# Moving one matmul pass and one Relu behind the neighbouring work in a two-layer interaction network

### What is the reference?

```python
x0 = inputs; h = inputs; finals = []
for i in range(2):
    z = einsum('bhd,bmd->bhmd', h, x0).reshape(batch, H * M, dim)
    out = relu(einsum('bcd,oc->bod', z, Ws[i]) + bs[i][None, :, None])
    if i == 0:
        h = out[:, :64, :]
        finals.append(out[:, 64:, :])
    else:
        finals.append(out)
return sum(concatenate(finals, axis=1), axis=-1)   # (1024, 192)
```

### Which lines change?

The squares' pass of chunk c leaves the end of its own layer 0 group. It is now issued behind the first passes (high parts and floats) of the next group in the order, which is one of layer 1, and ahead of that group's low parts. The first two chunks, which go through the head of the program, are as before. On ScalarE the Relu that makes h for chunk c+1 moves from ahead of the fetch of the field copy and the rounding of group (1,c,1) to behind them.

```diff
@@ ScalarE, body of the loop over c
                 if c > 0:
                     fetch_p(c, 1)
-                if c + 1 < CHUNKS:
-                    relu_h(c + 1)
                 if c + 2 < CHUNKS:
                     fetch_a(c + 2)
                 high((1, c, 1))
+                if c + 1 < CHUNKS:
+                    relu_h(c + 1)
@@ TensorE, end of lows(item)
                 if last:
                     last.then_inc(group_done, 1)
-                if layer == 0:
-                    pe.wait_ge(sq_ready, c - 1)
-                    if c == 2:
-                        pe.wait_ge(wsq_ready, 2)
-                    nc.tensor.matmul(bank(item), wsq[:], sq[:], start=False, stop=True).then_inc(layer0_done, 1)
+
+            def squares_pass(c):
+                pe.wait_ge(sq_ready, c - 1)
+                if c == 2:
+                    pe.wait_ge(wsq_ready, 2)
+                nc.tensor.matmul(bank0(c), wsq[:], sq[:], start=False, stop=True).then_inc(layer0_done, 1)
@@ TensorE, loop over the groups
-            for item in ORDER[2:]:
+            for n, item in enumerate(ORDER[2:], 2):
                 wait_bank(item)
                 floats(item, highs(item))
+                if ORDER[n - 1][0] == 0 and n > 2:
+                    squares_pass(ORDER[n - 1][1])
                 lows(item)
```

### Where does the old version spend its time?

How to read it: one execution, slowest core, us unless ns; L and a number is a source line. 1 busy time by engine, 2 the same in 40 slices (tenths; PEclk the granted TensorE clock), 3 DMA queues, 4 the chain that set the end, 5 groups by cost and what they waited for, 6 DMA issues and landing times.

```text
span 265.8 us, 3076 instructions; the slowest of 8 cores (263.0 to 265.8 us)
## 1 busy us (share of the span) xinstructions
PE 252.3 (95%) x905; PEld 171.0 (64%) x905; DVE 230.3 (87%) x204; ACT 234.5 (88%) x486; POOL 235.0 (88%) x84
## 2 busy tenths in 40 slices
PE   1899889999999999999999999999999999999994
PEld 1344456675866768586776758586775858577772
DVE  1529988899999999999999999999999999988951
ACT  3657999999999989999899999999899999988921
POOL 1452999999999999999999999999999999998980
PEclk9999999999999999999999999999999999999998
DMA  6995518274662728365471838457380746052000
GB/s 141 320 281 200 119 35 205 118 164 192 133 225 63 223 92 183 153 147 208 108 248 33 186 140 176 179 121 239 78 236 42 179 179 152 6 113 55 0 0 10
DMA packets 12593, 37.76 MB, mean 142 GB/s; under 512 B 1440, under 2 KB 2016, under 8 KB 10784
## 3 DMA queue, kind: packets, MB, share of 16 engines
q1 hardware_dynamic: 12272, 37.20, 50.4%
q10 hardware_dynamic: 224, 0.23, 0.4%
q0 software_dynamic: 80, 0.13, 0.3%
HBM read 21.73 MB, written 0.10 MB: 82 GB/s over the span
## 4 chain that ended last, share of the span: by engine, by line
PE 60%; ACT 19%; DVE 11%; issue 5%; DMA 3%; SPq 0%; POOL 0%; ACTq 0%; DVEq 0%
PE out L596 16%; PE out L583 11%; PE out L582 11%; PE out L615 11%; ACT zh L286 7%; DVE z L455 6%; ACT out L304 5%; DMA p_sb<-w 3%; PE out L526 2%; PE out L618 2%; PE out L602 2%; PE out L601 2%; ACT p_ps L316 2%; ACT zh L289 2%; ACT r L322 2%
## 5 line engine op out<-in xcount | busy, mean ns | idle before, releaser
L391 POOL TENSOR_TENSOR zl<-z,zh 128x1536 fp32r<-128x1536 f32 (+2 forms) x70 | 224.0, 3228 | 10.7 <-ACT zh L286 9.4
L455 DVE TENSOR_TENSOR z<-p_ps,q_sb 128x1536 f32<-128x1536 f32 (+1 forms) x63 | 121.6, 1931 | 7.8 <-PE out L596 5.5
L286 ACT ACTIVATE zh<-z 128x1536 fp32r<-128x1536 f32 (+2 forms) x70 | 95.3, 1370 | 8.5 <-DVE z L455 8.5
L582 PE MATMUL out<-zh,w1h 128*128 128x512 f32 x185 | 73.5, 397 | 0.0
L583 PE MATMUL out<-zh,w1l 128*128 128x512 f32 x185 | 73.1, 395 | 0.0
L615 PE MATMUL out<-zl,w1h 128*128 128x512 f32 x185 | 61.4, 439 | 0.7 <-POOL zl L391 0.7
L615 PEld LDWEIGHTS out<-zl,w1h 128*128 128x128 f32 x185 | 34.7, 188 | 17.5 <-issue 8.9
L596 PE MATMUL out<-z,w0f 128*128 128x512 f32 x98 | 44.3, 592 | 0.0
L583 PEld LDWEIGHTS out<-zh,w1l 128*128 128x128 f32 x185 | 34.8, 188 | 8.6 <-issue 0.2
L582 PEld LDWEIGHTS out<-zh,w1h 128*128 128x128 f32 x185 | 34.8, 188 | 8.4 <-issue 0.3
L304 ACT ACTIVATE out<-out,small_sb 64x64 f32<-64x64 f32 x128 | 35.3, 275 | 0.4
(11 more groups left out here) (59 smaller groups left out, 197.0 us busy)
## 6 DMA issues: line engine op xcount, KB each, us to landing
q_sb<-spread SPq DMA_DIRECT2D x14, 1280.0 KB, 8.6
p_sb<-h SPq DMA_DIRECT2D x60, 256.0 KB, 3.9
w1f<-w SPq DMA_DIRECT2D x4, 256.0 KB, 9.5
q_sb<-spread SPq DMA_DIRECT2D x1, 768.0 KB, 8.4
q_sb<-spread SPq DMA_DIRECT2D x1, 512.0 KB, 9.3
p_sb<-w SPq DMA_DIRECT2D x2, 128.0 KB, 6.9
p_sb<-w SPq DMA_DIRECT2D x1, 256.0 KB, 7.0
p_sb<-picks ACTq DMA_DIRECT2D x1, 160.0 KB, 3.0
```

The costliest lines, as they stand in the source:

```text
L286: nc.scalar.activation(zh[:, slot(item), some], z[:, slot(item), some], ACT.Copy).then_inc(zh_ready, 1)
L391: nc.gpsimd.tensor_tensor(zl[:, slot(item), some], z[:, slot(item), some], zh[:, slot(item), some].bitcast(F32), ALU.subtract).then_inc(zl ...
L455: nc.vector.tensor_tensor(z[:, slot(item), 0:n], p.unsqueeze(1).to_broadcast([P, n, N]), q[:, 0:n], ALU.mult).then_inc(z_ready, 1)
L582: nc.tensor.matmul(bank(item), wh[j], zh[:, slot(item), j], start=opens(item, j), stop=False)
```

### How long did it take before?

| what | before |
|---|---|
| median of three runs | 266.98 us |
| profiled execution: its time / span of its slowest core | 267.64 / 265.8 us |
| TensorE (PE) busy | 252.3 us, 95% |
| GpSimd (POOL) busy | 235.0 us, 88% |
| ScalarE (ACT) busy | 234.5 us, 88% |
| VectorE (DVE) busy | 230.3 us, 87% |
| h spread to p_sb, per DMA | 256 KB, 3.9 us from issue to landing |
| fields loaded to q_sb, per DMA | 1280 KB, 8.6 us |

### What happened to the run time?

Change in run time: +1.6%.

The changed kernel takes 271.0 us (median of 4 runs, 270.54 to 271.38) against 266.85 us before on the same chip. The ratio is 1.016, with a 95% interval of 1.0146 to 1.0174. That is about 4.3 us more, where 2.6 us less was forecast. The profiled execution took 270.69 us.

A forecast was written before the change was run, and what follows sets the result against it. The prediction took TensorE, 95% busy, to bound the steady part. From 267.0 us it took 3.9 us for the gaps and added back 1.3 us, giving 264.4 us, with a range of 262.3 to 267.1 us.

The forecast's parts named there:

- The gap on TensorE: TensorE's idle time ahead of the squares' pass: nearly all of it would go, 3.9 us in all.
- five gaps of 0.5 us: TensorE idle ahead of the squares' pass, 0.5 us each time, nearly all to be removed.
- a long one of 1.4 us at the start: TensorE's longest gap ahead of the squares' pass, about 1.4 us, nearly all to be removed.
- The path of h: The Relu and the copies spreading h come about 2.0 us later, still just in time for the fetch of p.
- The cover of the Relu: ScalarE's chain to the squares grows by 0.68 us, covered by the 1.9 us of the next group's high parts.
- The allowance: About 1.3 us taken back for near collisions of h and ScalarE's chain, and for GpSimd, nearly as full.
- the other side: Where the Relu moves over 3 us, ScalarE stalls some 0.5 us at p's fetch: about 269 us; chance of slower 0.14.

### Why was the prediction wrong?

**The main cause.** The Relu that makes h was moved behind a rounding on ScalarE, and that alone costs more than the moved pass gains. The pass moved alone makes the kernel faster, 264.14 us against 266.65. The Relu moved alone makes it slower, 272.65 us. Together they give 271.0 us. The Relu costs in two ways of about 3.3 us each in the time of the slowest core: it closes a loop through the load of fields, and it stands in a circle of ScalarE and VectorE. With the load of fields issued ahead of the spread of h, the changed kernel's ratio falls from 1.016 to 1.0038; what is left above the 0.9914 of the pass alone is the second way. The second way is on every core: from the first float pass of layer 0's group of chunk 2 (about 30 us into the span) to its last pass TensorE takes 232.2 to 232.7 us with both moves and the load put ahead, and 228.4 to 228.6 us with the pass moved alone. The first way costs little on some cores and much on others: with the load behind the spread that stretch is 232.8 us on one core and 236.4 us on the slowest.

**The gap on TensorE: mechanism right, size too large.** The prediction removed five gaps of 0.5 us and a long one of 1.4 us at the start, 3.9 us in all. Moving the pass alone gained 2.3 to 2.5 us. The five gaps are nearly all of that gain: two chunks took 29.88 us in place of 30.39. The term that was mis-sized is the long one. In the trace of the pass moved alone TensorE passes it without a stop and then meets GpSimd: its next groups' low passes start at 38.47, 41.92 and 45.37 us, 3.45 us apart, where they lay 2.95 us apart before. So the next group of layer 0 starts 16.61 us after the float passes ahead of that gap began, in place of 17.06: 0.45 us of the 1.4 us were won, and the rest came back as waits for GpSimd, over which TensorE had no lead there.

**The path of h: followed one step too short.** The prediction saw that h would be spread 2 to over 3 us later and asked whether it would still be in time for the fetch of p. It was: no wait for p_sb of that kind shows after. But the load of a later chunk's fields stands behind the four spreads in the same queue, so it was late as well. This is the wait that the prediction lacked. The Relu, now behind the fetch of the field copy, made that fetch wait for a load which is itself issued behind the Relu. In the trace after, the longest turn of the loop in the steady part takes 0.54 us for the fetch, 1.37 for the rounding, 0.70 for the Relu, 3.29 for the issues of the spread and 10.00 until the load's data is used, 15.90 us in all, against TensorE's 14.94 us a chunk; ten turns took 15.32 us on average. On the slowest core ScalarE waited 8.5 us for the field load, where it had waited for none. Issuing the load ahead of the spread cut this to 0.4 us and the time by 1.2%, about 3.3 us; the same edit in the kernel before changed nothing (ratio 0.9998). The load needs nothing of h, yet is issued 3.29 us after the first spread. On the page DMA: Bandwidth & Descriptors, section Anatomy of one DMA — SWDGE (gpsimd) path, the Trainium skill says of the DMA engines in general that they do not wait on semaphores: any such wait happens on the issuing sequencer before dispatch. By that rule what stands behind a waiting DMA in program order waits too, and the trace agrees: the load was issued at 136.31 us, right behind the four issues that had begun at 133.02 us when h was ready.

**The cover of the Relu: counted for the wrong engine.** The prediction had ScalarE's chain grow by the Relu's 0.68 us and held that the 1.9 us which TensorE's pass gained would cover it. That cover shields TensorE's wait for the squares only. Behind the rounding the Relu stands in a circle of ScalarE and VectorE, which has no such room. In the kernel with both moves and the load put ahead, a rounding starts at 144.88 us, after 0.4 us of waiting for VectorE's product. ScalarE then works without a stop, the Relu among the rest, until 155.63 us; VectorE, which waits for the last rounding of that stretch, works until 159.81 us; and the next such rounding starts at 159.85 us. That turn takes 14.97 us and the next 15.47 us, so two chunks take 30.44 us, on TensorE too (142.70 to 173.14), where with the pass moved alone they take 29.88. With the pass moved alone the same stretch, from the rounding to VectorE's start, takes 10.19 us (143.33 to 153.52) in place of 10.79, nearly the Relu's length less, and the rounding waits for no product. By estimate the circle without the Relu, 0.6 us less in each turn, would take 29.2 us for two chunks, less than TensorE's 29.88. GpSimd, which takes its input from the roundings, stands idle 0.9 us in two chunks of 30.44 us. ScalarE's waits for products come to 11.2 us there and to 3.5 us with the pass alone. With the Relu ahead of the rounding, between it and the fetch, the whole cost is gone: 263.79 us. The circle is read from the traces. No run changed it and nothing else: that last one shortened the loop through the load as well.

**The allowance and the other side.** The 1.3 us taken back for near collisions stood against costs of about 6.6 us. The way to a slower kernel that was named, a stall of the fetch of p and 269 us, had the right start (h late by over 3 us) and the wrong victim; the time came out 2 us above it and 3.9 us above the upper end of the range.

### What carries over to other kernels?

When an instruction moves later, follow what it releases through every queue behind it, back to the engine it stands on: add up the loop, with issue times and landing times, and compare it with the busiest engine's work per round. From the profile before, with its 8.6 us for a load to land, the sum is 0.54 + 1.37 + 0.70 + 3.29 + 8.6 = 14.5 us against TensorE's 14.94 us: too near to be taken as safe, and in the kernel after the load's part was 10.00 us. Do the same for a circle of two engines that wait for each other. A short instruction that an engine does while it would otherwise wait costs nothing. Put behind what the engine waits for, it adds its length to that engine's chain (here 0.56 us in two chunks for a Relu of 0.67 us), and slack won at one waiter does not cover the others. A load that needs nothing of the DMAs ahead of it in its queue is better issued ahead of them. The Trainium skill's page DMA: Bandwidth & Descriptors, section Rules for kernel authors, advises to issue a DMA early and wait late. The runs agree where the load was on the path (1.2%) and show no gain where it was not.

### What was not expected of the hardware?

The same 1280 KB load took 5.9 us from issue to landing when issued ahead of the spread, and 9.3 us behind it, in kernels that differ in nothing else. Together the four issues of 256 KB each hold SyncE's queue for 3.19 us, so the load behind them is issued late by that much. Its own issue took 1.19 us behind them and 0.33 us ahead of them. The rest of the difference is put down to sharing the transfer with the spread, which is inferred: issued ahead, the load went out at 138.53 us, when no spread was being issued (these began at 131.50 and 146.97 us). With the Relu moved alone a single load took 10.48 us and made that turn of the loop the longest.

The cores differ more than expected. In the changed kernel ScalarE's wait for the load came to 3.1 us on one core and 8.5 us on the slowest, and the spans lay between 264.4 and 268.9 us; before, they lay between 263.0 and 265.8 us.
